# The row transform of a unit in four parts among the next boxes (fractal stage of a four-layer network)

**Trace summary.** How to read it: one execution, slowest core, us unless ns; L and a number is a source line. 1 busy time by engine, 2 the same in 40 slices (tenths; PEclk the granted TensorE clock), 3 DMA queues, 4 the chain that set the end, 5 groups by cost and what they waited for, 6 DMA issues and landing times. The chain is left out here.

```text
span 7623.4 us, 110163 instructions
## 1 busy us (share of the span) xinstructions
PE 6686.0 (88%) x36704; PEld 4281.4 (56%) x36704; DVE 5414.4 (71%) x10761; ACT 4040.8 (53%) x6054; POOL 326.3 (4%) x274
## 2 busy tenths in 40 slices
PE   4999999999999899499999889999999999537997
PEld 2555555555555555377777646665666666423443
DVE  8999999999999997556676755555555554366665
ACT  4888988888988899322222233434434343101121
POOL 0000000000000000010000000000000000000010
PEclk9999999999999999799999999999999999668998
DMA  2122222222222211566666586767666675599999
GB/s 83 74 74 75 74 75 74 75 74 75 74 75 74 75 74 50 159 211 193 206 214 204 195 216 160 178 160 181 168 174 169 170 179 141 181 325 270 327 316 300
DMA packets 793696, 1176.91 MB, mean 154 GB/s; under 512 B 201842, under 2 KB 683618, under 8 KB 780226
## 3 DMA queue, kind: packets, MB, share of 16 engines
q1 hardware_dynamic: 640450, 916.81, 40.0%
q10 hardware_dynamic: 133120, 140.54, 7.1%
q0 software_dynamic: 19712, 114.31, 3.8%
HBM read 706.59 MB, written 464.91 MB: 154 GB/s over the span
## 5 line engine op out<-in xcount | busy, mean ns | idle before, releaser
L454 PE MATMUL a_PS<-a_H,a_band 128*128 128x448 f32 x5120 | 2117.0, 569 | 272.8 <-DVE a_H L556 189.4
L454 PEld LDWEIGHTS a_PS<-a_H,a_band 128*128 128x128 f32 x5120 | 990.5, 200 | 1242.2 <-issue 1020.2
L1279 PE MATMUL d_PS<-d_N,d_Bd 128*128 128x504 f32 x3072 | 1375.8, 600 | 79.8 <-ACT d_R L1386 56.4
L369 ACT ACTIVATE a_L<-a_PS,a_eps 128x896 f32<-128x896 f32 x1024 | 1024.1, 1000 | 296.6 <-PE a_PS L454 295.9
L1279 PEld LDWEIGHTS d_PS<-d_N,d_Bd 128*128 128x128 f32 x3072 | 577.3, 194 | 734.8 <-issue 730.8
L1462 DVE TENSOR_TENSOR d_X<-d_R,d_X 128x504 f32<-128x504 f32 x512 | 347.8, 679 | 877.2 <-ACT d_R L1386 876.2
L378 ACT ACTIVATE a_X<-a_L,a_alp 128x224 f32<-128x224 f32 x1024 | 820.1, 801 | 15.3 <-DVE a_L L565 15.3
L1386 ACT ACTIVATE d_R<-d_PS,d_b 128x504 f32<-128x504 f32 x512 | 346.7, 680 | 780.4 <-PE d_PS L1279 677.3
L1137 DVE SCALAR_TENSOR_TENSOR c_XO<-c_PS,c_XC 128x128 f32<-128x128 f32 x1792 | 470.7, 406 | 314.7 <-PE c_PS L1009 314.7
L563 DVE TENSOR_TENSOR a_L<-a_L 128x1792 f32<-128x1792 f32 x256 | 517.2, 2020 | 180.0 <-ACT a_L L369 180.0
L1590 DVE TENSOR_TENSOR e_OUT<-e_PS,e_X 112x224 f32<-112x224 f32 x1024 | 428.7, 537 | 276.3 <-PE e_PS L1544 156.0
(11 more groups left out here) (185 smaller groups left out, 8137.8 us busy)
## 6 DMA issues: line engine op xcount, KB each, us to landing
d_X<-tmp_x SPq DMA_DIRECT2D x512, 252.0 KB, 5.0
a_X<-in_x SPq DMA_DIRECT2D x32, 3584.0 KB, 11.6
c_XC<-tmp_x SPq DMA_DIRECT2D x224, 512.0 KB, 4.8
tmp_x<-d_X SPq DMA_DIRECT2D x512, 204.8 KB
tmp_x<-a_X SPq DMA_DIRECT2D x32, 3136.0 KB, 11.6
tmp_x<-c_XO SPq DMA_DIRECT2D x128, 784.0 KB, 7.0
d_XR<-tmp_x ACTq DMA_DIRECT2D x256, 392.0 KB, 5.5
e_X<-tmp_x SPq DMA_DIRECT2D x128, 784.0 KB, 18.1
```

The lines of the kernel that those rows point to most:

```text
L369: act.activation(out, PS[:, b0:b0 + 2, 0:2 * W], ACT.Ln, bias=eps[:, 0:1]).then_inc(sem["ln_done"], 1)
L454: last = pe.matmul(PS[:, 2 * (j % 2) + k, 0:2 * W], band[:, pos, :], Hb[:, u % 2, level, y1:y1 + HALF, :].rearrange("p y c -> p (y c)"), s ...
L1279: last = pe.matmul(PS[:, c % 2, 0:NW], Bd[:, c * 3 + s, :], N2[:, c % 4, :, s:s + NY], start=(s == 0), stop=(s == 2))
```

**Timings so far.**

- time, median of 3 runs (us): 7614.62 (7609.52 to 7618.22)
- profiled execution, its time / span (us): 7624.95 / 7623.4
- granted TensorE clock, mean of the span: 0.938
- 300 to 2800 us (fractal stage): PE, DVE, ACT busy (us of 2500): 2277.66, 2329.63, 2237.68
- box matmuls (L454), whole span: records, busy, mean: 5120, 2117.0 us, 569 ns
- logs (L369): count, busy, idle before for L454: 1024, 1024.1 us, 295.9 us
- L563: count, busy, idle before for the logs: 256, 517.2 us, 180.0 us
- row transform (L465): records, busy: 4096, 436.3 us

**Computes.**

```python
x = sample_min_max_scaling(x)                       # layer 0: local fractal dimension
measures = stack([box_sum(x, r) for r in (2, 4, 8, 16)])
alphas = slope of log(measures + 1e-7) over log(r)
out = (alphas - moving_mean) / sqrt(moving_var + 1e-3) * gamma + beta
# layer 1, its forward part: only 32 x 32 modes are kept
v = einsum('kn,bcxn->bcxk', D, v)                   # cosine transform along y
v = rfft(v, axis=-2)                                # Fourier transform along x (the rows)
vt = v[..., :32, :32]
```

**Change tried.** The row transform is cut into four parts of two logical matmuls each (four records). Parts 0, 1 and 2 stand behind the first, second and third group of boxes of the same turn, part 3 behind the fourth. The waits for x1 and for the evicted bank stand ahead of part 0; the semaphore for the finished transform is raised behind part 3. Where a turn has no boxes, all four parts run in a row. Results and their places are the same.

```diff
--- before.py
+++ after.py
@@ -439,9 +439,11 @@
 
         @block.tensor
         def _(pe):
-            def boxes(s, u):
+            def boxes(s, u, row_turn):
                 after(pe, sem["h_ready"], U(s, u) + 1)
                 for j in range(4):
+                    if j > 0 and row_turn:
+                        over_rows(*row_turn, j - 1)
                     yh, sp_ = divmod(j, 2)
                     after(pe, sem["ln_done"], U(s, u) * 4 + (j - 1))
                     for k in range(2):
@@ -456,16 +458,18 @@
                                              start=(n == 0), stop=(n == len(taps) - 1))
                     last.then_inc(sem["m_ready"], 1)
 
-            def over_rows(s, u):
+            def over_rows(s, u, part):
 
                 t, cg = divmod(u, NCG)
-                after(pe, sem["x1_ready"], U(s, u) + 1)
-                after(pe, sem["zev_done"], U(s, u) - 1)
-                for yq in range(NYQ):
+                if part == 0:
+                    after(pe, sem["x1_ready"], U(s, u) + 1)
+                    after(pe, sem["zev_done"], U(s, u) - 1)
+                for yq in range(NYQ * part // 4, NYQ * (part + 1) // 4):
                     last = pe.matmul(PS[0:YQ * CG, 4 + u % 2, yq * 64:yq * 64 + 64],
                                      X1[:, u % 4, yq * YQ:yq * YQ + YQ, :].rearrange("p y c -> p (y c)"),
                                      Fr[:, t, :], start=True, stop=True)
-                last.then_inc(sem["zps_ready"], 1)
+                if part == 3:
+                    last.then_inc(sem["zps_ready"], 1)
 
             def over_columns(s, w):
 
@@ -482,12 +486,12 @@
 
             def body(prev, cur, nxt):
                 for u in range(UN):
+                    rows = (cur, u - 2) if cur and u >= 2 else (prev, UN - 2 + u) if prev and u < 2 else None
                     if cur:
-                        boxes(cur, u)
-                    if cur and u >= 2:
-                        over_rows(cur, u - 2)
-                    elif prev and u < 2:
-                        over_rows(prev, UN - 2 + u)
+                        boxes(cur, u, rows)
+                    if rows:
+                        for part in range(0 if not cur else 3, 4):
+                            over_rows(*rows, part)
                     if prev and u in (1, 3):
                         over_columns(prev, PAIRS - 2 + u // 2)
                     if cur and u >= 5 and u % 2 == 1:
```

**After the run.** Run time went up by 3.3%.

The kernel with the change takes 7867.53 us (median of 4 runs, 7861.62 to 7875.72) against 7616.42 us before (7609.52 to 7626.15, also 4 runs): ratio 1.0329, 95% interval 1.0312 to 1.0347, 251 us slower. The profiled execution took 7861.62 us, its span is 7860.1 us, its mean granted clock 0.944.

The account below looks back on a forecast made before the run. The prediction took a one-unit loop through x1, 12.2 to 12.3 us, to bound the fractal stage. About 160 us from the loop and 80 us from TensorE's lower clock, on top of 7616.42 us before, led to 7855 us, range 7720 to 8010.

Parts of the forecast that it names:

- A loop of one unit sets the stage: Fractal stage: L563 to x1, three parts, 14 box matmuls and the last log form a loop of 12.2 us, 12.3 with hand-overs.
- The terms of the loop: L563 to x1 4.24 us; three parts at 0.45, 1.35; 14 box matmuls 5.3; to the last log 0.3; log 0.99.
- The wait for x1 is about 2 us, and over 2 us in about every second unit: Boxes reach the first part about 2 us early; TensorE idles over 2 us mid-unit in about every second unit.
- 0.6 us a unit, 160 us, from the loop: Fractal stage, 256 units: those running below 11.9 us rise to the loop's length; 0.6 us a unit, about 160 us.
- 80 us from the lower clock: Boxes slowed after TensorE's mid-unit idling: 1.8 us in every second unit would be 230 us; a third taken, 80.
- The strongest other side: the parts fill TensorE's own waits for the logs: Parts fill TensorE's log waits and keep its clock up; saving 0.3 us a unit gives 7540 us; chance of faster 0.04.

**Why the prediction was right.**

The forecast was 7855 us (7720 to 8010), slower; measured were 7867.53. Its steps, one by one.

**A loop of one unit sets the stage. Held, and this is the main cause.** The forecast said that the first row part, put behind the first group of boxes, waits for an x1 that VectorE makes only behind the `combine` that follows the sums which release those boxes, and that x1, three parts, three groups of boxes and the last log then stand in a row in front of the next `combine`: 12.2 to 12.3 us. In the trace of the changed kernel this row is 12.11 us long, and 105 of 255 turns are 12.1 to 12.2 us, while 138 turns of the kernel before were shorter than 12.05. Of TensorE's waits in the changed kernel this one has the largest sum (100 to 3300 us: us in total, times, longest; L468 are the row parts, L579 makes x1); in the whole kernel before, the row transform waited 2.1 us for x1:

```profile
PE a_PS L468 <- DVE a_X L579: 367.0, 243, 2.8
```

With the parts in place but reading the x1 of one unit earlier, the kernel took 7675.61 us: 192 of the 251 us came back. With the parts back behind all boxes and only the wait for x1 kept behind the first group it took 7664.6 us, 48 more than before. Neither half costs much, 59 and 48 us; both together cost 251, because the loops without one of them are 11.3 and 11.0 us long, below the mean turn of 11.79, and only the full row of 12.11 is above it. With all four parts behind the first group, so that the row holds one more, it took 8040.79 us, and the turns of 12.1 became 12.5. So the main cause of the 251 us is this loop through x1. The 105 turns of 12.1 to 12.2 us all had a granted clock of 1.00, so no lower clock explains them.

TensorE's matmuls keep the order of the program, so the boxes that needed no x1 stood behind a part that did. The Trainium skill, "TensorE: Matmul & The Clock Gate", section "Step-by-step: what each phase is for", says the same: only weight loads are pulled ahead, "The MATMULs themselves stay in program order". The trace agrees: the four box matmuls at 1508.08 us, whose sums were done at 1500.74, start right behind a part that had waited for x1 until 1507.63.

**The terms of the loop. Right in sum, three of them off by a little.** `combine` and `add` to x1: 4.24 forecast, 4.24 measured. A part was put at 0.45 us; in the changed kernel the second and third take 0.35 each (1509.63 to 1509.98, 1512.30 to 1512.65), the first, after a stop, 0.45, so 1.15 in place of 1.35. The 14 box matmuls take 5.43 us in place of 5.3, and the last log follows 0.20 us behind the start of the last part in place of 0.3. That is why the loop came out at 12.11.

**The wait for x1 is about 2 us, and over 2 us in about every second unit. Too much.** TensorE waited 367.0 us for x1 in 243 turns (100 to 3300 us), 1.5 us each, at most 2.8. The wait was over 2 us in 55 of the 255 turns, not in half of them.

**0.6 us a unit, 160 us, from the loop. Held.** The distances between `combine`s of the changed kernel, each set against the same one before: the 106 below 12.3 us gained 85.6 us. The 32 of 13.6 to 13.9 us would have gained 387.2 - 314.5 = 72.7 us had they been 12.1 long, the 9 of 15.1 to 15.3 us 108.9 - 100.0 = 8.9. Together 167 us. The turns that VectorE fills (12.3 to 13.3, and 14.0 us) changed by -3.6 us in all.

**80 us from the lower clock. Held as a sum, by some luck.** The same 41 turns were longer than 12.1 by 53.6 and 27.9 us, together 81.5. A turn of each kind in the changed kernel (start and end, length; busy time and count of PE, PEld, DVE, ACT, POOL; granted clock, DMA share, GB/s):

```profile
1503.34:1515.45 12.11, 9.40 (x43) 5.67 (x42) 7.62 (x10) 10.74 (x17) 0.00 (x0) 1.00 0.00 0
1528.29:1542.15 13.86, 11.07 (x43) 6.50 (x42) 11.65 (x16) 10.74 (x17) 0.00 (x0) 0.88 0.01 2
2929.59:2944.83 15.24, 12.53 (x43) 7.43 (x42) 7.62 (x9) 10.69 (x17) 0.00 (x0) 0.78 0.00 0
```

The same count of matmuls and of ScalarE's instructions, granted clock 1.00, 0.88 and 0.78, and 12.11, 13.86 and 15.24 us. It is so in every turn: the 105 of 12.1 to 12.2 us have 1.00, the 32 of 13.6 to 13.9 us 0.87 or 0.88, the 9 of 15.1 to 15.3 us 0.77 or 0.78. The forecast took a third of "every second unit", 43 turns at 1.8 us; it was 41 at 2.0. That third was a guess between none and all, and no row had shown it; that it came out is luck. The mean granted clock even rose (0.96 before, 0.97 after, 96 to 3006 us), and turns with a granted clock below 0.97 became fewer, 64 before and 42 after: so the share of slow time did not grow. Before, 42 of the 64 were in turns of 11.1 to 12.2 us; now the slow boxes lie in the loop and its turns come out longer. No run tried the clock on its own, and what the slow turns cost before was not measured.

**The strongest other side: the parts fill TensorE's own waits for the logs. Half true.** That wait was 72.2 us in the stage before (us in total, times, longest):

```profile
PE a_PS L454 <- ACT a_L L369: 72.2, 63, 1.5
```

It is gone from the list after the change. But what the logs wait for TensorE rose from 295.9 to 515.2 us. With the parts in place and reading the older x1 the wait was gone as well, and the kernel was still 59 us slower than before. So filling it brought no gain that any run shows.

**What the forecast left out.** A second loop, through ScalarE: the third group waits for the banks of the first log. It stands at 10.8 to 10.9 us in the kernel before (36 turns) and hid under the 12.1. It showed when the parts were moved one group later (7694.61 us, 78 more than before): there 49 turns took 11.2 us. Another loop runs through ScalarE's copy of the row transform's result, which the first part waits for: it set turns at 11.3 us once the wait for x1 was gone.

**What to carry to other kernels.**

Work that is moved into the gaps of an in-order engine brings its waits along: ask when its input is ready in that very turn, not whether it was always ready where it stood before. Then add up the row from that input to the next turn's same input; if the sum is longer than a turn, it is the new turn, however idle each engine looks. Here the row was 12.11 us, the mean turn 11.79. A mean turn hides this, since a floor lifts only the short turns: list the distances between starts of one line, and look at the shortest.

**What was not expected of the hardware.**

The same part in the same kernel met stops of nearly the same length and went on at either clock: after 2.71 us at 1507.63 the four boxes behind the part took 1.72 us and the granted clock of the turn was 1.00; after 2.71 us at 2933.89 they took 3.30 and it was 0.78. In the turn that began at 1668.64 a stop of 2.34 us was enough:

```profile
1672.92 0.61 PE L468 MATMUL a_PS<-a_F,a_X 128*112 128x64 f32 x4 [2.34 <-DVE a_X L579]
1673.36 2.71 PE L456 MATMUL a_PS<-a_H,a_band 128*128 128x448 f32 x4
1675.87 0.88 PE L468 MATMUL a_PS<-a_F,a_X 128*112 128x64 f32 x4
1676.53 2.89 PE L456 MATMUL a_PS<-a_H,a_band 128*128 128x448 f32 x6
1679.26 0.51 PE L468 MATMUL a_PS<-a_F,a_X 128*112 128x64 f32 x4
```

The first four boxes take 2.71 us instead of 1.72, the part 0.88 instead of 0.51; at 1679.26 the full clock, 2.4 GHz, is back from 1.2. Over the whole stage, 70 turns of the changed kernel had a stop for x1 of 1.78 to 2.79 us: all 41 turns of 13.6 to 15.3 us are among them, and the other 29 kept a granted clock of 1.00. Of the 177 turns with a shorter stop none had a lower clock. Nor is the length of this stop enough to go by: with all four parts in one piece behind the first group, 54 turns with stops of only 1.40 to 1.63 us had the lower clock, and 78 turns with stops of 1.0 to 1.63 us had not. So a stop is a chance of a slow turn, not a slow turn, and the loss has to be read from the turns.
